# A delta-rule scan on one core: keys in PSUM, products folded on GpSimd before TensorE sums them

**Profile.** How to read it: one execution, slowest core, us unless ns; L and a number is a source line. 1 busy time by engine, 2 the same in 40 slices (tenths; PEclk the granted TensorE clock), 3 DMA queues, 4 the chain that set the end, 5 groups by cost and what they waited for, 6 DMA issues and landing times. The chain is left out here.

```text
span 2934.2 us, 28859 instructions
## 1 busy us (share of the span) xinstructions
PE 2330.3 (79%) x9134; PEld 1626.8 (55%) x9134; DVE 1837.4 (63%) x2270; ACT 1045.7 (36%) x1974; POOL 980.0 (33%) x709
## 2 busy tenths in 40 slices
PE   5888888788887318999962568889888898888888
PEld 3555555555554116666640346567665666656776
DVE  4665666667665384000004999888898888988941
ACT  2554455445444101222111123344333443334423
POOL 0111112111111004333222566544565545655530
PEclk6888888889888656999986779889888898899989
DMA  2000000000000100323222222112221122211200
GB/s 81 14 14 13 22 18 13 13 27 13 13 16 17 72 0 19 83 60 86 56 34 87 54 54 63 43 37 63 54 63 37 42 63 54 63 41 46 53 15 10
DMA packets 105329, 119.19 MB, mean 41 GB/s; under 512 B 35096, under 2 KB 95593, under 8 KB 102940
## 3 DMA queue, kind: packets, MB, share of 16 engines
q1 hardware_dynamic: 88264, 101.93, 12.3%
q0 software_dynamic: 11520, 10.85, 2.2%
q10 hardware_dynamic: 5460, 5.41, 0.6%
HBM read 68.60 MB, written 49.52 MB: 40 GB/s over the span
## 5 line engine op out<-in xcount | busy, mean ns | idle before, releaser
L1398 POOL TENSOR_TENSOR d_mqp<-d_state,d_qkvb 128x1024 f32<-128x1024 f32 x165 | 487.2, 2953 | 511.9 <-DVE d_state L1826 509.5
L289 POOL TENSOR_TENSOR tmp<-tmp 128x330 f32<-128x330 f32 x128 | 135.6, 1073 | 824.6 <-ACT tmp L538 824.6
L1538 PE MATMUL d_py<-d_wex,d_xt 128*128 128x256 f32 x1344 | 337.0, 402 | 35.8 <-ACT d_xt L1697 35.8
L1538 PEld LDWEIGHTS d_py<-d_wex,d_xt 128*128 128x128 f32 x1344 | 258.5, 200 | 84.4 <-ACT d_xt L1697 50.7
L1817 DVE TENSOR_TENSOR d_mk<-d_state,d_qkvb 128x1024 f32<-128x1024 f32 x165 | 218.1, 1322 | 13.0 <-issue 8.8
L1820 DVE TENSOR_REDUCE d_rk<-d_mk 128x64 f32<-128x1088 f32 x165 | 212.2, 1286 | 20.7 <-POOL d_mk L1381 7.8
L1598 PE MATMUL d_po<-d_mqp,d_ident 128*128 128x256 f32 x896 | 207.4, 392 | 13.1 <-POOL d_mqp L1398 13.1
L1826 DVE TENSOR_TENSOR d_state<-d_state,d_outer 128x1024 f32<-128x1024 f32 x165 | 202.1, 1225 | 6.0
L1823 DVE TENSOR_TENSOR d_outer<-d_u,d_qkvb 128x1024 f32<-128x1024 f32 x165 | 202.1, 1225 | 5.7
L1598 PEld LDWEIGHTS d_po<-d_mqp,d_ident 128*128 128x128 f32 x896 | 176.7, 198 | 45.1 <-POOL d_mqp L1398 14.8
L1429 PE MATMUL d_pj<-d_wqkvb,d_nt 128*128 128x512 f32 x336 | 194.9, 708 | 0.0
(11 more groups left out here) (267 smaller groups left out, 4127.3 us busy)
## 6 DMA issues: line engine op xcount, KB each, us to landing
proj_rows<-d_pr SPq DMA_DIRECT2D x42, 512.0 KB, 2.6
d_qkvb<-proj_rows SPq DMA_DIRECT2D x56, 384.0 KB, 6.6
e_w<-in_w SPq DMA_DIRECT2D x8, 1028.0 KB
e_w<-in_w SPq DMA_DIRECT2D x8, 1024.0 KB
d_h<-acc_rows SPq DMA_DIRECT2D x42, 128.0 KB
o_rows<-d_o SPq DMA_DIRECT2D x56, 96.0 KB, 2.1
d_otm<-o_rows SPq DMA_DIRECT2D x42, 128.0 KB, 2.2
out_dram<-d_outb ACTq DMA_DIRECT2D x41, 128.0 KB
```

The lines of the kernel that those rows point to most:

```text
L1398: V.tensor_tensor(out, heads(S[:]), along_i(D[c.par][:, t, 0:HD]), ALU.mult).then_inc(s_mq, 1)
L1538: last = V.matmul(py[:, 0:C], xt[q % 2][:, n // CT, c, :], wex[:, c, e * C:(e + 1) * C], start=False, stop=q == 3 and n == 2 * CT - 1)
```

**Old kernel.**

- median of 3 runs: 2938.51 us (2936.46 to 2946.53)
- the profiled execution: 2936.11 us, span 2934.2 us
- granted TensorE clock, mean: 0.854
- busy over the span: PE 79%, DVE 63%, ACT 36%, POOL 33%
- 2100 to 2200 us, a stretch of the chunk loop: PE 89.7, DVE 90.2, ACT 42.3, POOL 55.7 us busy of 100
- one chunk of the loop (router's first reduction at 2307.01 and at 2399.11 us): 92.1 us
- VectorE, mean of one: `mk`, reduction, outer product, state: 1.32, 1.29, 1.23, 1.23 us
- GpSimd, mean of one product with the query: 2.95 us
- TensorE on the sums of planes (`d_po`, `d_pt`): 207.4 + 122.3 us, 896 + 448 instructions
- VectorE on the residual's add, 2100 to 2500 us: 4 x 3.09 us

**Task.**

```python
proj = normed @ w_qkvb + b_qkvb
q, k, v, beta_pre = jnp.split(proj, 4, axis=-1)      # 16 heads of 16
beta = jax.nn.sigmoid(beta_pre)
k = k / jnp.maximum(jnp.linalg.norm(k, axis=-1, keepdims=True), NORM_EPS)
def step(S, inp):                                    # over t, S is 16 x 16 per head
    q_t, k_t, v_t, beta_t = inp
    retrieval = jnp.einsum('bhij,bhj->bhi', S, k_t)
    S = S + jnp.einsum('bhi,bhj->bhij', beta_t * (v_t - retrieval), k_t)
    o_t = jnp.einsum('bhij,bhj->bhi', S, q_t)
    return (S, o_t)
_, out_t = lax.scan(step, S0, (q, k, v, beta))
h = x + out @ w_out + b_out                          # the residual
...
# expert layer: layer norm, softmax router, top-1 of 8 experts, residual
```

**Modification.**

- GpSimd writes the query product in its natural order (`mq`, two buffers), then adds its two halves in j into `fold`; the product now stands ahead of `value` in GpSimd's order. TensorE sums 8 planes of `fold` instead of 16 of `mqp`.
- The normalised keys (`kn`), the retrieval sums (`rk`) and the keys' squares (`ks`) are in a PSUM tile `pk`. The banks for it come from `pf`, which now shares `pj`, with two waits for that on TensorE.
- The residual's add (`add_base`) and a new add for the logarithm of beta (`beta_sum`) are on GpSimd; ScalarE makes the latter's second operand (`bneg`). VectorE takes the statistics of `h3` after step 7 instead of 5.

```diff
-        mqp = [sb(f"mqp{n}", [128, 4, HD * DH]) for n in range(2)]
+        mq = [sb(f"mq{n}", [128, HD * DH]) for n in range(2)]
+        fold = [sb(f"fold{n}", [128, 4, HD * DH // 2]) for n in range(2)]
...
-        pf = [pb(f"pf{n}", [128, 512]) for n in range(2)]
+        pf = [pj[:, n * 512:(n + 1) * 512] for n in range(2)]
+        pk = pb("pk", [128, 1024])
+        kn = pk[:, 0:CH * HD].rearrange("p (t n) -> p t n", n=HD)
+        rk, ks = (pk[:, a:a + n] for a, n in ((CH * HD, HD), (CH * HD + HD, CH * HH)))
...
@@ gpsimd, steps @@
+                    wait(pool, s_fold, c.of(CH, t - 1))
+                    pool.sem_inc(s_turn, 1)
+                    pool.wait_ge(s_st, c.of(CH, t + 1))
+                    pool.sem_inc(s_turn, 1)
+                    V.tensor_tensor(heads(mq[t % 2][:]), heads(S[:]), along_i(D[c.par][:, t, 0:HD]), ALU.mult).then_inc(s_mq, 1)
                     if t + 1 < steps_of(c):
                         value(c, t + 1)
                     n = t // OB
                     wait(pool, s_red, c.of(NOB, n - 1))
                     pool.sem_inc(s_turn, 1)
-                    pool.wait_ge(s_st, c.of(CH, t + 1))
+                    pool.wait_ge(s_mq, c.of(CH, t + 1))
                     pool.sem_inc(s_turn, 1)
-                    out = mqp[(c.par + n) % 2][:, t % OB, :].rearrange("p (j h i) -> p h i j", h=HH, i=DH)
-                    V.tensor_tensor(out, heads(S[:]), along_i(D[c.par][:, t, 0:HD]), ALU.mult).then_inc(s_mq, 1)
+                    x = mq[t % 2][:].rearrange("p (r j) -> p j r", j=DH)
+                    out = fold[(c.par + n) % 2][:, t % OB, :].rearrange("p (j r) -> p j r", r=HD)
+                    V.tensor_tensor(out, x[:, 0:DH // 2], x[:, DH // 2:], ALU.add).then_inc(s_fold, 1)
+
+            def add_base(k):
...
+                V.tensor_tensor(h3[k.par][:], wo[:], base[k.par][:], ALU.add).then_inc(s_h3, 1)
+
+            def beta_sum(k):
...
+                V.tensor_tensor(bab[:], bab[:], bneg[:], ALU.add).then_inc(s_bl, 1)
...
                 if delta:
                     steps(c, 2, 5)
                 if post:
+                    add_base(c + (-1))
+                if delta:
+                    steps(c, 5, 8)
+                if post:
                     rstd3(c + (-1))
                 if delta:
-                    steps(c, 5, CH)
+                    steps(c, 8, 11)
+                if prep:
+                    beta_sum(c + 1)
+                if delta:
+                    steps(c, 11, CH)
...
@@ tensor @@
                 wait(pe, s_fe, k.of(BANKS, -1))
+                pe.wait_ge(s_pre, prepared(k))
...
+                if i == 1 and prep:
+                    pe.wait_ge(s_pre, prepared(k + 1))
...
-                pe.wait_ge(s_mq, c.of(CH, min(OB * (n + 1), steps_of(c))))
+                pe.wait_ge(s_fold, c.of(CH, min(OB * (n + 1), steps_of(c))))
...
-                x = mqp[(c.par + n) % 2][:].rearrange("p t (j r) -> p t j r", j=DH)
-                for j in range(DH):
-                    last = V.matmul(out, ident[:], x[:, :, j, :], start=j == 0, stop=j == DH - 1)
+                x = fold[(c.par + n) % 2][:].rearrange("p t (j r) -> p t j r", r=HD)
+                for j in range(DH // 2):
+                    last = V.matmul(out, ident[:], x[:, :, j, :], start=j == 0, stop=j == DH // 2 - 1)
...
@@ scalar @@
+                V.activation(bneg[:], d[:, :, 3 * HD:4 * HD], ACT.Relu, scale=-1.0)
...
-                V.activation(d[:, :, 3 * HD:4 * HD], d[:, :, 3 * HD:4 * HD], ACT.Exp).then_inc(s_beta, 1)
+                V.activation(d[:, :, 3 * HD:4 * HD], bab[:], ACT.Exp, scale=-1.0).then_inc(s_beta, 1)
...
@@ vector @@
-                _, k, _, b = (col(n) for n in range(4))
+                k, b = kn[:, t, :], col(3)
...
-                V.tensor_reduce(rk[:], mk[t % 2][:], AX.X, ALU.add).then_inc(s_rk, 1)
+                V.tensor_reduce(rk, mk[t % 2][:], AX.X, ALU.add).then_inc(s_rk, 1)
...
-                l_step.then(V.tensor_tensor(u[:], rk[:], b, ALU.mult))
+                l_step.then(V.tensor_tensor(u[:], rk, b, ALU.mult))
...
-                l_kb.then(V.tensor_reduce(ss[:], ksq[:].rearrange("p t (h j) -> p (t h) j", h=HH), AX.X, ALU.add))
-                V.tensor_scalar(ss[:], ss[:], 1e-12, None, ALU.max).then_inc(s_ss, 1)
-                dve.wait_ge(s_sp, k.of(1, 1))
-                b = D[k.par][:, :, 3 * HD:4 * HD]
-                V.scalar_tensor_tensor(b, b, 0.0, bab[:], ALU.min, ALU.subtract).then_inc(s_bl, 1)
+                l_kb.then(V.tensor_reduce(ks, ksq[:].rearrange("p t (h j) -> p (t h) j", h=HH), AX.X, ALU.add))
+                V.tensor_scalar(ss[:], ks, 1e-12, None, ALU.max).then_inc(s_ss, 1)
...
                 if delta:
-                    steps(c, 2, 5)
+                    steps(c, 2, 7)
                 if post:
-                    add_base(c + (-1))
+                    stats3(c + (-1))
                 if delta:
-                    steps(c, 5, 8)
-                if delta:
-                    steps(c, 8, 11)
+                    steps(c, 7, 11)
```

More of the change, by code:

```diff
@@ L1184, in phase_delta @@
         O = [sb(f"o{p}", [128, CH, HD]) for p in range(2)]
-        ksq, bab = sb("ksq", [128, CH, HD]), sb("bab", [128, CH, HD])
+        ksq, bab, bneg = (sb(n, [128, CH, HD]) for n in ("ksq", "bab", "bneg"))
         ss, inv = sb("ss", [128, CH * HH]), sb("inv", [128, CH * HH])
@@ L1188, in phase_delta @@
         mk = [sb(f"mk{n}", [128, HD, DH + 1]) for n in range(2)]
-        mqp = [sb(f"mqp{n}", [128, 4, HD * DH]) for n in range(2)]
-        brest = [mqp[n][0:3].rearrange("p t n -> p (t n)")[:, 0:NB] for n in range(2)]
-        bias = mqp[0][0:3].rearrange("p t n -> p (t n)")[:, NB:2 * NB]
-        rk, u = sb("rk", [128, HD]), sb("u", [128, HD])
+        mq = [sb(f"mq{n}", [128, HD * DH]) for n in range(2)]
+        fold = [sb(f"fold{n}", [128, 4, HD * DH // 2]) for n in range(2)]
+        xw = [sb(f"xw{n}", [128, E8, C]) for n in range(2)]
+        brest = [fold[n][0:3].rearrange("p t n -> p (t n)")[:, 0:NB] for n in range(2)]
+        bias = xw[0][0:3].rearrange("p e n -> p (e n)")[:, 0:NB]
+        u = sb("u", [128, HD])
         otm = sb("otm", [128, NT3, C])
@@ L1203, in phase_delta @@
         mask, mr, wm = sb("mask", [128, NT3, E8]), sb("mr", [128, NT3]), sb("wm", [128, NT3, E8])
-        xw = [sb(f"xw{n}", [128, E8, C]) for n in range(2)]
         xt = [sb(f"xt{n}", [128, 2, CT, 128]) for n in range(2)]
@@ L1226, in phase_delta @@
             "weighted", "xt_done", "xt_evac", "out_summed", "out_evac", "out_stored"))
-        s_red, s_oev = sem("o_reduced"), sem("o_evac")
+        s_red, s_oev, s_fold = sem("o_reduced"), sem("o_evac"), sem("mq_folded")
         s_l1, s_l3, s_lstep, s_lrt, s_lkb, s_st, s_mq, s_pv, s_pv3, s_nd, s_vin, s_rk = (sem(n) for n in (
@@ L1394, in steps @@
                     pool.sem_inc(s_turn, 1)
-                    pool.wait_ge(s_st, c.of(CH, t + 1))
+                    pool.wait_ge(s_mq, c.of(CH, t + 1))
                     pool.sem_inc(s_turn, 1)
-                    out = mqp[(c.par + n) % 2][:, t % OB, :].rearrange("p (j h i) -> p h i j", h=HH, i=DH)
-                    V.tensor_tensor(out, heads(S[:]), along_i(D[c.par][:, t, 0:HD]), ALU.mult).then_inc(s_mq, 1)
+                    x = mq[t % 2][:].rearrange("p (r j) -> p j r", j=DH)
+                    out = fold[(c.par + n) % 2][:, t % OB, :].rearrange("p (j r) -> p j r", r=HD)
+                    V.tensor_tensor(out, x[:, 0:DH // 2], x[:, DH // 2:], ALU.add).then_inc(s_fold, 1)
+            def add_base(k):
+                pool.wait_ge(s_woe, k.of(NT3, NT3))
+                pool.sem_inc(s_turn, 1)
+                pool.wait_ge(s_base, k.of(1, 1))
+                pool.sem_inc(s_turn, 1)
+                wait(pool, s_yd, k.of(NT3, -NT3))
+                pool.sem_inc(s_turn, 1)
+                V.tensor_tensor(h3[k.par][:], wo[:], base[k.par][:], ALU.add).then_inc(s_h3, 1)
+            def beta_sum(k):
+                pool.wait_ge(s_sp, k.of(1, 1))
+                pool.sem_inc(s_turn, 1)
+                V.tensor_tensor(bab[:], bab[:], bneg[:], ALU.add).then_inc(s_bl, 1)
             def body(c, prep, delta, post, routed, loads=True):
@@ L1407, in body, with prologue @@
                 if post:
+                    add_base(c + (-1))
+                if delta:
+                    steps(c, 5, 8)
+                if post:
                     rstd3(c + (-1))
                 if delta:
-                    steps(c, 5, CH)
-            schedule(pool, body, lambda: rstd1(Turn(0)))
+                    steps(c, 8, 11)
[3 more added lines that the diff above has]
+                    steps(c, 11, CH)
+            def prologue():
+                rstd1(Turn(0))
+                beta_sum(Turn(0))
+            schedule(pool, body, prologue)
         @block.tensor
@@ L1512, in post_b, with prepared @@
                 multiply_tile(2).then_inc(s_lg, 1)
+            def prepared(k):
```

(13 more changed lines are left out.)

**Predicted.** TensorE bounds full chunks by a little; after the change VectorE's chain would. Eleven chunks save 4.2 us each, 46 us; the first two lose about 3 to 6 each: 2897 us, range 2855 to 2950.

**After the run.** The edit cost 1.6% of the run time.

The changed kernel takes 2988.73 us (median of 4, 2978.67 to 2993.3) against 2940.94 us for the kernel before, run beside it. The ratio is 1.0157, with a 95% interval of 1.0131 to 1.0183: slower by 48 us, clear of noise though under 2%.

What follows compares the result with a forecast made beforehand.

Steps and rivals of the forecast that it cites:

- this placement: GpSimd's value column behind its product: 2.37 + 0.43 us and some 0.15 of hand-over, reduction starting at 2.95 us instead of 1.35.
- keys in PSUM free GpSimd from VectorE: Scan steps: with keys and sums in PSUM the mutual hold-up of VectorE and GpSimd goes, most of 0.65 us of `u`.
- the step of 7.0 us: One scan step on VectorE's chain: 2.95 + 1.29 + 0.22 + 1.23 + 1.23 + 0.1 = 7.0 us against 6.1.
- the chunk of 87 to 88 us: Full chunk of the last phase: 5.3 + 11 x 7.0 + about 5 us, against 92.1; 4.2 us less, eleven times.
- the first two chunks: Start of the scan, where VectorE alone is the limit: they lose about 3 to 6 us each.
- TensorE's 11 us: Full chunks: halving three sums of products takes some 11 us of TensorE's chunk, so VectorE's chain becomes the limit.
- the 4.2 that was forecast for another reason: Full chunks: 4.2 us less each, with VectorE's chain as the limit at 87 to 88 us against 92.1.
- The other way that the forecast named: Scan steps: PSUM doesn't free GpSimd, or its longer queue delays steps; 8 us steps, chunks near 99, 3010 us; slower 0.20.

**Why the prediction was wrong: the order of GpSimd's queue was seen, its length was not priced.**

**The main cause.** The change puts GpSimd's value column (-v, beside the key products), which VectorE's next reduction needs, behind GpSimd's product with the new state. VectorE then stands idle in most steps until 2.35 us of product and 0.42 us of value column are done: 231.1 us of waiting over the phase, 7.8 before. A step takes 7.02 us where it took 6.1. With the value column alone put ahead of the product again, the changed kernel takes 2925.75 us instead of 2988.73, 0.9930 of the kernel before; so this one placement turns a gain of 20 us into a loss of 48. Made alone in the kernel before, the same move costs 143 us. The forecast had seen this placement and priced it rightly in a usual step; it failed on the rest of GpSimd's queue.

**Where the error lies.** The forecast was 2897 us; its own terms add up to 2898 to 2904. It expected 42 us less from the ten chunks of the loop, which took 13 more: some 55 of the 92 us between forecast and measurement. The chunk behind them is 10 us off, the last one 13, and the first two 5 to 10.

**Right: keys in PSUM free GpSimd from VectorE.** The forecast was that the product would run beside VectorE's key product (2.37 us instead of 3.31) and that `u` would fall to 0.22. It measured 2.35 and 0.23. With the keys and sums put back in SBUF the product took 3.28 us again, the step grew to 8.54 us and the time to 3240.93. That agrees with the Trainium skill, SBUF — State Buffer, section "SBUF: two separate sides", which says that a VectorE instruction with two SBUF inputs and a GpSimd instruction that reads SBUF exclude each other for the whole instruction; here a key product of 1.23 us delays the product by about 0.9 us if the key is in SBUF, and by nothing if it is in PSUM.

**Right: the step of 7.0 us.** The forecast added 2.95 us up to the reduction and 4.07 behind it; 2.92 and 4.10 were measured, 7.02 in all.

**Wrong: the chunk of 87 to 88 us.** The forecast summed 5.3 + 11 x 7.0 + 5 us for VectorE and took 4.2 us off each of eleven chunks. The chunk measured 93.3 us, 1.3 more than before. The failed term is GpSimd's other work, which the sum put at nothing: the new fold, the residual's and beta's adds and the small `rstd` operations. The fold alone is 2.22 us, and what queues behind it reaches into the next state: the residual's and beta's adds hold the state's subtraction (2.05 us instead of 1.22, twice a chunk), and `rstd1` and `rstd3` push two products back (steps of 8.1 and 7.4 us). That makes the twelve steps 85.9 us instead of 82.3. Behind the last step the product holds the keys' normalisation (2.21 us instead of 0.96) and the fold holds the router's mask (1.43 instead of 0.18), so the rest of a chunk takes 6.25 and 9.4 us in turn, where the forecast put 5 (3.4 and 6.3 in the kernel before). With the fold on contiguous halves, 1.29 us, and the value column still behind, the holds of the state are gone, a chunk takes 90.4 us and the kernel 2956.02 us: the fold's layout is 33 us of the loss. With the value column ahead as well the kernel takes 2890.29 us, 98 less than the changed one, which is about the sum of the two edits (63 and 33).

**Wrong: the first two chunks.** They were given 3 to 6 us each and lost 16.5 together. There VectorE has no slack, so every lengthened step shows: the usual one grew from 6.08 to 7.10 us, and the work that left VectorE gives back only part of that. With the value column ahead of the product these two chunks take 161.7 us, against 159.8 before and 176.3 after the change.

**Left out: the last chunk.** The forecast counted the last scanned chunk but one among its eleven and said nothing of the last; they lost 6.1 and 13.4 us. In the last one, 6.6 of the 13.4 us are longer steps, 2.8 the router and keys ahead of them, and 4.1 a longer wait for the logits behind them. In that wait ScalarE stands 11.2 us for GpSimd's `shift3`, computed from statistics that the change takes two steps later and, on GpSimd, behind the products and folds of three more steps; with ScalarE, TensorE waits 9.3 us for its rows. With both edits (value ahead, short fold) that chunk takes 72.0 us as against 72.8 before, but ScalarE still waits 9.0 us for `shift3`; so the late steps are shown as a cause, and what the later place of the statistics costs is not.

**Half right: TensorE's 11 us.** The sums of planes fell from 23.0 to 12.6 us a chunk, close to the forecast. But TensorE's whole chunk of 92.1 us was taken to fall by as much. With the value column ahead and the short fold, where VectorE has 8.6 to 12.3 us to spare, the chunk is still 88.2 us: by the rows, a queue on ScalarE, 8.7 us long, is bare beside a sum of 3.62 us, where in the kernel before (8.0 us long) it was nearly covered by one of 7.07. No run shortened that queue, so this cause is read and not tested. So even without GpSimd's delays the ten chunks gained no more than 4 us each, which is about the 4.2 that was forecast for another reason.

**The other way that the forecast named.** It was that PSUM would not free GpSimd, or that GpSimd's longer queue would delay the steps, with 8 us a step and 3010 us. Half of it came: PSUM did free both engines, and the longer queue did delay VectorE, but through the few steps of 7.4 to 8.1 us and the end of the chunk, while the usual step stayed at 7.02.

**The rival that fell.** That GpSimd simply has too much work, in whatever order, would have left the time above 2970 us with the value column moved; it fell to 2925.75. And the shorter fold, a microsecond less in each of 165 steps, left the usual step at 7.04 us.

What stays open: what each of the two adds that went to GpSimd costs by itself was not measured, and the runs of both edits, of the order in the kernel before and of the keys in SBUF were timed once. The stretch ahead of the first step of the scan took between 1588.9 and 1607.2 us in the seven profiled executions, and up to 11 us apart where the code of that stretch is the same; so some 10 us of a single time are not the edit's. Counted from the first step to the end, the profiled executions took 1341.6 us before, 1387.9 after the change, 1322.6 with the value column ahead, 1349.6 with the short fold, 1281.9 with both, 1498.2 with the order alone in the kernel before and 1633.8 with the keys in SBUF. By that count the placement costs 65 us in the changed kernel and 157 in the one before, the fold's layout 38 us, and PSUM gives 246.

**What to carry to other kernels.**

When an engine off the critical path hands two things to the critical one, price them in its queue order: a 0.42 us write that stood behind a 2.35 us product cost 63 us here, and moving it needed no more than two lines. Sum the queue of the helping engine over a whole turn, with everything that the change adds to it, before calling any of it hidden; and when work is taken from an engine, ask what else ran beside that work, as ScalarE's queue did here beside TensorE's sums.

**What the runs showed of the hardware.**

- A GpSimd add that reads with a step of 64 bytes is much slower: 512 elements took 2.22 us, and 1.29 us with contiguous inputs. The Trainium skill, GPSIMD Engine Reference, section "Performance pitfalls for Q7 kernels", gives half as much again for reads of SBUF with steps over 8 bytes; here it is 72% more, so the measurement decides. Writing with a step cost next to nothing: the product of 1024 elements took 2.36 us written in order and 2.37 to 2.38 written plane by plane, with a step of 256 bytes.
- GpSimd's power of 3 and of 6 elements per partition took 0.88 and 1.35 us, the latter as long as an add of 512 contiguous elements (1.29); in two steps of a chunk they stand ahead of the product.
- A VectorE operation with one tensor in SBUF and constants (the mask, 24 elements) was also held by a GpSimd instruction (1.43 us instead of 0.18), while reductions (1.29 us) and statistics (1.08 us) ran on unhindered beside one. The bound on the keys' squares, 48 elements, took 1.59 us beside a GpSimd product with its input in SBUF, and 0.21 us beside one with its input in PSUM, as the change has it.
